# A recommendation network on one core: output layer with the activations stationary, one store, and the feature steps of the next part some strips earlier

## The chip, the cores and the metric

The kernel runs on one core of a Trainium2 chip. The metric is the device time of one execution in microseconds (us); the median of three runs is compared. The profile and the trace come from one more execution, taken by the hardware profiler.

## The reference

2048 samples, each with 13 dense numbers and 26 table indices. All in float32:

```python
fm = emb_table[arange(26), cat_idx]              # 26 rows of 128 for each sample
h = relu(dense_x @ Wd1 + bd1)                    # 13 -> 512
h = relu(h @ Wd2 + bd2)                          # -> 256
dense = relu(h @ Wdf + bdf)                      # -> 128
Z = concatenate([fm, dense[:, None, :]], axis=1) # 27 x 128
S = einsum('bie,bje->bij', Z, Z)
x = concatenate([S[:, iu, ju], dense], axis=-1)  # the 351 pairs i < j, and dense
x = relu(x @ Wt1 + bt1)                          # 479 -> 1024
x = relu(x @ Wt2 + bt2)                          # -> 1024
x = relu(x @ Wt3 + bt3)                          # -> 512
x = relu(x @ Wt4 + bt4)                          # -> 256
y = sigmoid(x @ Wo + bo)                         # -> 1
```

## The kernel before

**Layers.** The batch is worked in 8 parts of 256 samples (`PARTS`). Activations lie transposed, features on the 128 partitions and the 256 samples of a part along the free axis. Each number is kept as two rounded halves (a high and a low one), and a product is three matmuls, high by high, high by low, low by high (lines 729 to 733). A *strip* is 128 output columns of a layer. A part has 22 strips, called s0 to s21 here: t1 has 8 (12 matmuls of 256 columns each), t2 8 (24 matmuls), t3 4 (24), t4 2 (12). ScalarE (ACT) evacuates a strip with the relu and writes the high half, VectorE (DVE) makes the low half from it (lines 628 to 639 and 548 to 561). Two accumulators take turns (`ACCS`), so a strip waits until the last but one has been split (lines 690 to 696).

**Features.** GpSimd (POOL) gathers the table rows, 26 indirect DMAs of 128 rows for each tile of 128 samples, 16 tiles in all (lines 490 to 500). There are two buffers of a tile (`SLOTS`), so tile t waits until tile t-2 is flipped. A part has two tiles (k = 0 and 1; tiles 2 and 3 are those of part 1). For each tile there is a *flip* (TensorE (PE) transposes 16 and then 10 blocks of 128x128 into banks of PSUM, four blocks a bank; lines 743 to 763) and four *pair* steps of 64 small matmuls (line 779). The transposes of a bank wait for the gathers of their own four categories, the last bank of a tile for categories 24 and 25. DVE copies the even banks out and ACT the odd ones (lines 578 to 585 and 665 to 672). Four banks are there, so a bank waits for the copy of the one four before. Then come two *regroup* steps for the whole part (8 and 5 transposes, line 762) and two *stack* steps (4 transposes each, line 793), whose results ACT and DVE bring as x to the next part's t1. "dense" (lines 676 and 597) brings in the fourth block of x.

**The order of the work.** It is one list, `STEPS`, which all engines walk through in the same order (loops at lines 540, 613 and 684). For each part, `mixed` (line 156) takes the 22 strips and weaves the 16 feature steps of the following part between them: `NEXT_AT` (lines 150 to 153) gives for each step its *place*, the number of the strip that it stands before (22 is behind the last). At the end stands ("out", part). The last part (line 170) has strips and "out" only.

**Weights.** t2's weights (8 pieces) are loaded as float32 through two raw buffers, converted by ACT and split by DVE during part 0 (step "piece", lines 653 to 664 and 566 to 577). A load waits until the piece two before has been split (line 467). The pieces go to three slots; a piece from the fourth on waits for the strip that used its slot and for the store of the split piece to memory (lines 658 to 662, 455 to 458). In later parts the pieces that aren't held are loaded back (lines 478 to 482). In part 0 the pieces stand at places 1, 3, 5 and 9 to 13 (line 162).

**Output layer.** "out" (lines 735 to 742) takes an accumulator: two matmuls (each two instructions) with a column of Wo as the stationary side and 256 columns of h4 moving, one row of results. ACT makes the sigmoid of 256 numbers on one partition, waits for the store of the part before (line 643), and stores the row (line 647). SyncE (SP) waits for all eight stores at the end (line 484).

Of the kernel before, what the change touches and what calls it, by code (L numbers as in the profile page):

```python
# [12 lines left out]
P = 128  # L13
# [3 lines left out]
CHUNK = 256  # L17
# [69 lines left out]
def strips_of(part, *layers):  # L87
    return [("strip", part, layer, m) for layer in layers for m in t2_order(part, layer)]
# [60 lines left out]

NEXT_AT = [(6, 8, 9, 10, 11, 12, 14, 15, 16, 17, 18, 19, 20, 21, 22, 22) for _ in PARTS]  # L150

NEXT_AT[0] = (9, 10, 12, 13, 14, 15, 19, 20, 21, 22, 22, 22, 22, 22, 22, 22)
NEXT_AT[1] = (8, 9, 10, 11, 12, 13, 15, 16, 17, 18, 19, 20, 21, 21, 22, 22)


def mixed(part, following):
    strips = strips_of(part, "t1", "t2", "t3", "t4")
    steps = [[s] for s in features(following, 0) + features(following, 1) + regroups(following)] + stacks(following)
    inserted = list(zip(NEXT_AT[part[0] // CHUNK], steps))
    if part == PARTS[0]:  # L160

        places = [2 * m + 1 for m in range(T2_SLOTS)] + [9 + m for m in range(8 - T2_SLOTS)]
        inserted += [(n, piece("t2", m)) for m, n in enumerate(places)]
    return woven(strips, *inserted) + [("out", part)]


STEPS = first_part()
for one, following in zip(PARTS, PARTS[1:]):
    STEPS += mixed(one, following)
STEPS += strips_of(PARTS[-1], "t1", "t2", "t3", "t4") + [("out", PARTS[-1])]  # L170

HALVES = {"flip": (range(0, 4), range(4, len(FLIPS))), "regroup": (range(0, 2), range(2, len(REGROUPS)))}


KINDS = ("spread", "stack", "acc", "split", "piece", "bank", "unit", "tile", "dense")


def counts(step):
    kind = step[0]
    split = kind in ("spread", "stack") or (kind == "strip" and step[2] not in ("df", "t4"))  # L180
    return {"spread": int(kind == "spread"), "stack": int(kind == "stack"),
            "acc": int(kind in ("strip", "out")), "split": int(split),
            "piece": int(kind == "piece"),
            "bank": len(HALVES[kind][step[-1]]) if kind in HALVES else 0,
            "unit": int(kind == "pair" and step[4] == 1), "tile": int(kind == "flip" and step[-1] == 1),
            "dense": int(kind == "dense")}
# [79 lines left out]
def dlrm(nc, xT, idx, table, ident, w1, w, biases, wo, bo, out):  # L266
    ctx = ExitStack()
    with ctx:
# [25 lines left out]
        wo_s = sb("wo_s", [P, 2])  # L294
        bo_s = sb("bo_s", [1, 1])
        row_of = sb("row_of", [P, TILES, CATS], U32)
        y = sb("y", [1, CHUNK])

# [34 lines left out]
        stack_high = sem("stack_high")  # L333
        acc_read = sem("acc_read")
        high_dense = sem("high_dense")
        odd_bank_read = sem("odd_bank_read")
# [3 lines left out]
        stack_done = sem("stack_done")  # L340
        acc_done = sem("acc_done")
        bank_done = sem("bank_done")
        unit_done = sem("unit_done")
# [4 lines left out]
        wide_x_raw, wide_w_raw = feats_flat[:, 0:B], feats_flat[:, B:B + 512]  # L348
        stacks_in = [unit[:, b].rearrange("p (h w) -> p h w", h=2) for b in range(2)]
        products = [unit[:, u, 0:UNIT * CATS].rearrange("p (g i) -> p i g", i=CATS) for u in range(2)]  # L350

# [94 lines left out]
        def _(sp):  # L446
# [36 lines left out]

            sp.wait_ge(y_out, 16 * len(PARTS))

# [117 lines left out]
        def _(act):  # L603
# [6 lines left out]

            nc.scalar.activation(y[0:1, 0:1], bo_s[0:1, 0:1], ACT.Sigmoid)

            for at, step in enumerate(STEPS):
# [26 lines left out]
                if kind == "out":  # L640
                    part = step[1][0] // CHUNK
                    if part:
                        act.wait_ge(y_out, 16 * part)
                    nc.scalar.activation(y[0:1, :], result_at(step, number)[0:1],
                                         ACT.Sigmoid, bias=bo_s[0:1, 0:1]).then_inc(acc_read, 1)
                    act.wait_ge(acc_read, number + 1)
                    act.dma_start(out[columns(step)].rearrange("b o -> o b"), y[0:1, :]
                                  ).then_inc(y_out, 16)
                if kind == "rest":
# [26 lines left out]
                if kind == "dense":  # L676
                    act.wait_ge(acc_read, dense_made(step[1]))
                    nc.scalar.activation(x[:, 0, 3, :], dense[:, columns(step)], ACT.Copy).then_inc(high_dense, 1)

        @block.tensor  # L680
        def _(pe):
            pe.wait_ge(constants_in, 16 * 4)

            for at, step in enumerate(STEPS):
# [50 lines left out]
                if kind == "out":  # L735

                    h4_at = max(n for n in range(at) if STEPS[n][0] == "strip" and STEPS[n][2] == "t4")
                    pe.wait_ge(acc_read, SO_FAR[h4_at + 1]["acc"])
                    for k in range(2):
                        mm = nc.tensor.matmul(result[0:1], wo_s[:, k:k + 1], h4[:, k, :],  # L740
                                              start=(k == 0), stop=(k == 1))
                    mm.then_inc(acc_done, 1)
                if kind in HALVES:
                    if kind == "regroup":

                        pe.wait_ge(even_unit_read, upto(now["unit"], odd=False))
                        pe.wait_ge(odd_unit_read, upto(now["unit"], odd=True))
# [48 lines left out]


# [34 lines left out]
```

## Time and profile before

| | us |
|---|---|
| median of 3 runs | 620.27 (619.99 to 624.17) |
| profiled execution | 621.15 |
| its span, first to last instruction | 619.30 |
| PE busy with matmuls | 566.2 (91%) |
| POOL busy | 397.5 (64%) |
| ACT / DVE busy | 241.4 / 215.8 |

Busy shares are of the span. The profile names PE matmul, PEld weight load, DVE VectorE, ACT ScalarE, POOL GpSimd, SP SyncE; L762 is line 762 of the kernel. A releaser is what ended a wait. "issue" is time in which the engine waited for nothing that the profile shows.

### The profile page before, as it was taken

To read this page: it belongs to the slowest core of one execution; us is meant where nothing else is said; L and a number is where in the kernel's file an instruction comes from. 1 tells how busy PE (TensorE), PEld (TensorE's weight loads), DVE (VectorE), ACT (ScalarE), POOL (GpSimd) and SP (SyncE) were. 2 spreads that over 40 slices of the span, in tenths; PEclk is the share of its full clock that TensorE was granted. 3 is DMA by queue.
4 is the path that set the end of the run, shared out by engine and by line. 5 is a ranking of instruction groups with operands and counts; after the bars stand their busy time and mean duration, and the time that the engine had idled before them with its cause. 6 is when DMAs were issued, how large, how long until landed. Compare 5 with 4: busy or idle time off the path is not lost.

```text
span 619.3 us, 18116 instructions
## 1 busy us (share of the span) xinstructions
PE 566.2 (91%) x8112; PEld 535.1 (86%) x8112; DVE 215.8 (35%) x493; ACT 241.4 (39%) x506; POOL 397.5 (64%) x421
## 2 busy tenths in 40 slices
PE   0997268989899999899999999999999999999998
PEld 0675258989698999899999999999989999999997
DVE  6764435533341224221432234132413143223111
ACT  1773423534342434242443344244424243434222
POOL 5777777777777777777777777777777777000000
PEclk9999659999999999999999999999999999999999
DMA  6645657895339333764357434933385336500430
GB/s 128 158 114 120 156 89 208 299 373 143 56 53 312 68 55 54 188 192 56 54 116 264 56 56 56 321 56 55 52 238 142 56 53 158 180 3 1 147 126 0
DMA packets 35445, 77.64 MB, mean 125 GB/s; under 512 B 7990, under 2 KB 23870, under 8 KB 30582
## 3 DMA queue, kind: packets, MB, share of 16 engines
q0 software_dynamic: 13312, 27.29, 27.7%
q1 hardware_dynamic: 21496, 49.01, 22.6%
q8 instruction: 64, 1.05, 0.7%
q10 hardware_dynamic: 562, 0.20, 0.2%
q14 instruction: 11, 0.09, 0.0%
HBM read 68.08 MB, written 8.40 MB: 123 GB/s over the span
## 4 chain that ended last, share of the span: by engine, by line
PE 87%; DVE 4%; DMA 3%; issue 3%; ACT 2%; SPq 0%; DVEq 0%
PE acc L730 68%; PE bank L762 9%; PE unit L779 8%; DVE wt L575 2%; DMA raw<-w_t 2%; PE unit L793 2%; PE acc L740 1%; DMA feats<-xT 1%; ACT wt L664 1%; DVE feats L584 1%; DVE rows L584 0%; ACT h L638 0%; ACT acc L639 0%; PE bank L703 0%; DVE feats L506 0%
## 5 line engine op out<-in xcount | busy, mean ns | idle before, releaser
L498 POOL DMA_INDIRECT gathered<-table,row_of x416 | 396.8, 954 | 129.8 <-issue 126.5
L730 PE MATMUL acc<-h,wt 128*128 128x256 f32 (+1 forms) x2232 | 298.2, 290 | 3.6 <-DVE h L560 1.7
L730 PEld LDWEIGHTS acc<-h,wt 128*128 128x128 f32 x2232 | 277.8, 191 | 10.0 <-DVE h L560 2.5
L638 ACT ACTIVATE h<-acc,bias 128x256 fp32r<-128x256 f32 (+1 forms) x104 | 51.1, 491 | 235.0 <-PE acc L730 235.0
L560 DVE TENSOR_TENSOR h<-acc,h 128x256 fp32r<-128x256 f32 (+1 forms) x104 | 46.3, 445 | 272.3 <-ACT acc L639 254.7
L730 PE MATMUL acc<-x,wt 126*128 126x256 f32 (+2 forms) x768 | 97.3, 287 | 2.5 <-DVE h L557 2.5
L730 PEld LDWEIGHTS acc<-x,wt 126*128 126x128 f32 (+2 forms) x768 | 94.2, 194 | 6.2 <-issue 3.1
L779 PE MATMUL unit<-feats 128*27 128x26 f32 x4096 | 53.0, 194 | 10.4 <-issue 7.8
L779 PEld LDWEIGHTS unit<-feats 128*27 128x27 f32 x4096 | 44.5, 106 | 20.8 <-issue 9.3
L762 PE MATMUL bank<-eye,gathered 128*128 128x128 f32 x416 | 52.1, 276 | 11.2 <-ACT feats L671 10.7
L671 ACT ACTIVATE feats<-bank 128x512 f32<-128x512 f32 (+1 forms) x56 | 56.1, 1096 | 6.9 <-PE bank L762 6.7
L762 PEld LDWEIGHTS bank<-eye,gathered 128*128 128x128 f32 x416 | 46.9, 142 | 12.3 <-issue 12.0
L584 DVE COPY feats<-bank 128x512 f32<-128x512 f32 (+1 forms) x56 | 55.1, 1055 | 0.3 <-PE bank L762 0.3
L633 ACT ACTIVATE h<-acc 128x256 fp32r<-128x256 f32 x64 | 24.5, 384 | 63.5 <-PE acc L730 63.4
L557 DVE SCALAR_TENSOR_TENSOR h<-acc,h 128x256 fp32r<-128x256 f32 x64 | 27.1, 424 | 61.8 <-ACT h L633 61.8
L639 ACT ACTIVATE acc<-acc,bias 128x256 f32<-128x256 f32 (+1 forms) x104 | 47.5, 457 | 0.0
L730 PE MATMUL acc<-h,wt_fourth 128*128 128x256 f32 x336 | 43.7, 286 | 1.0 <-issue 1.0
L730 PEld LDWEIGHTS acc<-h,wt_fourth 128*128 128x128 f32 x336 | 41.2, 191 | 1.3 <-issue 1.1
L575 DVE SCALAR_TENSOR_TENSOR wt<-raw,wt 128x256 fp32r<-128x256 f32 (+1 forms) x74 | 26.2, 419 | 24.6 <-ACT wt L664 24.6
L664 ACT ACTIVATE wt<-raw 128x1024 fp32r<-128x1024 f32 (+1 forms) x19 | 19.3, 1027 | 17.6 <-DMA raw<-w_t 17.6
L584 DVE COPY rows<-bank 128x104 f32<-128x104 f32 (+5 forms) x96 | 17.7, 205 | 15.8 <-PE bank L762 14.8
L703 PE MATMUL bank<-wt 128*128 128x512 f32 x16 | 5.3, 458 | 14.6 <-DVE wt L537 14.6
(46 smaller groups left out, 189.2 us busy)
## 6 DMA issues: line engine op xcount, KB each, us to landing
wt<-split_t SPq DMA_DIRECT2D x21, 1024.0 KB, 7.5
raw<-w_t SPq DMA_DIRECT2D x17, 512.0 KB, 5.4
split_t<-wt SPq DMA_DIRECT2D x8, 1024.0 KB, 10.9
wt_fourth<-split_t SPq DMA_DIRECT2D x8, 1024.0 KB
gathered<-table,row_of POOLq DMA_INDIRECT x416, 3.4
raw<-w_d SPq DMA_DIRECT2D x1, 512.0 KB
feats<-xT SPq DMA_DIRECT2D x4, 104.0 KB
rows<-idx SPq DMA_DIRECT2D x1, 208.0 KB, 2.7
```

Source lines behind the costliest of these rows:

```text
L498: nc.gpsimd.indirect_dma_start(gathered[:, t % SLOTS, c, :], None, table, bass.IndirectOffsetOnAxis(row_of[:, t, c:c + 1], 0)).then_inc(ga ...
L557: nc.vector.scalar_tensor_tensor(parts[1], given, 0.0, parts[0].bitcast(F32), ALU.max, ALU.subtract).then_inc(low_y, 1)
L560: nc.vector.tensor_tensor(parts[1], given, parts[0].bitcast(F32), ALU.subtract).then_inc(low_y, 1)
L575: final_low = nc.vector.scalar_tensor_tensor(low[:, some], given[:, some], 1.0, high[:, some], ALU.mult, ALU.subtract)
L584: final_copy = nc.vector.tensor_copy(to, given)
L638: nc.scalar.activation(parts[0], source, ACT.Relu, bias=b)
L639: nc.scalar.activation(source, source, ACT.Relu, bias=b).then_inc(acc_read, 1)
L664: nc.scalar.activation(piece_target(number, 0), piece_raw(number), ACT.Copy).then_inc(high_w, 1)
L671: final_copy = nc.scalar.activation(to, given, ACT.Copy)
L730: mm = nc.tensor.matmul(result, strip[0:height, a, k, :], given[0:height, b, k, :], start=(n == 0 and (a, b) == (0, 0)), stop=(n == len(bl ...
L762: mm = nc.tensor.transpose(bank[:, number % BANKS, q * P:(q + 1) * P], source, eye[:])
L779: mm = nc.tensor.matmul(unit[J * s:J * s + FEATS, u, v * CATS:(v + 1) * CATS], one, one[:, 0:CATS], start=True, stop=True)
```

## The change

- "out" of a part moves to place 1 of the next part (`out_of`); only the last part's stays at the end. It no longer takes an accumulator: its 2 columns of sums lie in the fourth feature bank, so it waits until that bank has been read, and the next flip waits for the sigmoid.
- h4 becomes the stationary side: for each of two halves of 128 samples and two blocks of h4 a matmul with one moving column (Wo), 128 samples on the partitions. The sigmoid works on 128 x 2. The results of all parts stay in y (128 x 16). At the very end PE transposes y to 16 x 128, ACT copies it out, and one store goes out. bo comes on 128 partitions.
- `NEXT_AT` has one row for all parts but the first: second flip at places 14 and 14 instead of 14 and 15, its pairs a place earlier, regroups at 19 and 19 instead of 20 and 21, stacks at 20 and 21 instead of 22 and 22. The row of its own that part 1 had is dropped. In part 0 the second flip goes from 19 and 20 to 16 and 16, what follows it from 21 and 22 to places 17 to 22.
- In part 0 the third piece of t2 goes from place 5 to place 8.

```diff
-NEXT_AT = [(6, 8, 9, 10, 11, 12, 14, 15, 16, 17, 18, 19, 20, 21, 22, 22) for _ in PARTS]
-
-NEXT_AT[0] = (9, 10, 12, 13, 14, 15, 19, 20, 21, 22, 22, 22, 22, 22, 22, 22)
-NEXT_AT[1] = (8, 9, 10, 11, 12, 13, 15, 16, 17, 18, 19, 20, 21, 21, 22, 22)
+NEXT_AT = [(6, 8, 9, 10, 11, 12, 14, 14, 15, 16, 17, 18, 19, 19, 20, 21) for _ in PARTS]
+
+NEXT_AT[0] = (9, 10, 12, 13, 14, 15, 16, 16, 17, 18, 18, 19, 20, 20, 21, 22)
+
+
+def out_of(part):
+
+    number = PARTS.index(part)
+    return [(1, [("out", PARTS[number - 1])])] if number else []
...
-    inserted = list(zip(NEXT_AT[part[0] // CHUNK], steps))
+    inserted = out_of(part) + list(zip(NEXT_AT[part[0] // CHUNK], steps))
     if part == PARTS[0]:
 
-        places = [2 * m + 1 for m in range(T2_SLOTS)] + [9 + m for m in range(8 - T2_SLOTS)]
+        places = [1, 3] + [6 + m for m in range(2, 8)]
         inserted += [(n, piece("t2", m)) for m, n in enumerate(places)]
-    return woven(strips, *inserted) + [("out", part)]
+    return woven(strips, *inserted)
...
-STEPS += strips_of(PARTS[-1], "t1", "t2", "t3", "t4") + [("out", PARTS[-1])]
+STEPS += woven(strips_of(PARTS[-1], "t1", "t2", "t3", "t4"), *out_of(PARTS[-1])) + [("out", PARTS[-1])]
...
-        y = sb("y", [1, CHUNK])
+        y = sb("y", [P, len(PARTS), CHUNK // P])
+        y_rows = sb("y_rows", [B // P, P])
...
+        out_sums, out_rows = bank[:, 3, 0:CHUNK // P], bank[0:B // P, 2, 0:P]
...
                 if kind == "out":
-                    part = step[1][0] // CHUNK
-                    if part:
-                        act.wait_ge(y_out, 16 * part)
-                    nc.scalar.activation(y[0:1, :], result_at(step, number)[0:1],
-                                         ACT.Sigmoid, bias=bo_s[0:1, 0:1]).then_inc(acc_read, 1)
-                    act.wait_ge(acc_read, number + 1)
-                    act.dma_start(out[columns(step)].rearrange("b o -> o b"), y[0:1, :]
-                                  ).then_inc(y_out, 16)
+
+                    part = now["out"]
+                    act.wait_ge(out_done, part + 1)
+                    nc.scalar.activation(y[:, part, :], out_sums, ACT.Sigmoid, bias=bo_s[:]).then_inc(out_read, 1)
...
+            act.wait_ge(y_turned, 1)
+            nc.scalar.activation(y_rows[:], out_rows, ACT.Copy).then_inc(y_rows_set, 1)
+            act.wait_ge(y_rows_set, 1)
+            act.dma_start(out.rearrange("(r p) o -> r (p o)", p=P), y_rows[:]).then_inc(y_out, 16)
...
                     pe.wait_ge(acc_read, SO_FAR[h4_at + 1]["acc"])
-                    for k in range(2):
-                        mm = nc.tensor.matmul(result[0:1], wo_s[:, k:k + 1], h4[:, k, :],
-                                              start=(k == 0), stop=(k == 1))
-                    mm.then_inc(acc_done, 1)
+
+                    pe.wait_ge(even_bank_read, upto(now["bank"], odd=False))
+                    pe.wait_ge(odd_bank_read, upto(now["bank"], odd=True))
+                    for h in range(CHUNK // P):
+                        for k in range(2):
+                            mm = nc.tensor.matmul(out_sums[:, h:h + 1], h4[:, k, h * P:(h + 1) * P], wo_s[:, k:k + 1],
+                                                  start=(k == 0), stop=(k == 1))
+                    mm.then_inc(out_done, 1)
                 if kind in HALVES:
+                    if kind == "flip" and now["out"] and step[2:] == (0, 0):
+
+                        pe.wait_ge(out_read, now["out"])
...
+            pe.wait_ge(out_read, len(PARTS))
+            nc.tensor.transpose(out_rows, y[:].rearrange("p c h -> p (c h)"), eye[:]).then_inc(y_turned, 1)
```

## Rows read from the trace of the kernel before

**Rows 1.** The page's head and its first part: busy time, share, instructions.

```profile
span 619.3 us, 18116 instructions
...
PE 566.2 (91%) x8112; PEld 535.1 (86%) x8112; DVE 215.8 (35%) x493; ACT 241.4 (39%) x506; POOL 397.5 (64%) x421
```

**Rows 2.** Waits of PE over the span: total us, times, longest us.

```profile
PE unit L779 <- issue: 7.8, 5, 1.9
...
PE acc L730 <- issue: 2.5, 2, 1.5
```

**Rows 3.** The chain that ended last, in order of time: start us, us, what.

```profile
207.47 1.75 PE bank L762 x16
...
260.69 1.83 issue
...
368.45 8.83 PE acc L730 x72
...
403.68 1.75 PE bank L762 x16
405.43 2.87 PE acc L730 x24
...
412.92 3.07 PE acc L730 x24
416.65 3.07 PE acc L730 x24
...
431.65 1.06 PE unit L793 x8
432.71 0.95 PE acc L740 x4
...
461.32 1.03 issue
```

**Rows 4.** Timeline of POOL: last gathers of tiles 3, 5 and 15 (start, us).

```profile
136.37 0.94 POOL L498 DMA_INDIRECT gathered<-table,row_of  x1 [0.30 <-issue]
...
201.44 0.95 POOL L498 DMA_INDIRECT gathered<-table,row_of  x1 [0.30 <-issue]
...
526.99 0.95 POOL L498 DMA_INDIRECT gathered<-table,row_of  x1 [0.30 <-issue]
```

**Rows 5.** The gathers' line by itself.

```profile
DMA to landing us min/median/max: 2.4/3.4/7.9
```

**Rows 6.** Timeline of ACT in part 0: conversions of t2's third and seventh piece.

```profile
103.19 1.06 ACT L664 ACTIVATE wt<-raw 128x1024 fp32r<-128x1024 f32 x1 [1.66 <-DMA raw<-w_t]
...
127.71 1.06 ACT L664 ACTIVATE wt<-raw 128x1024 fp32r<-128x1024 f32 x1 [4.04 <-DMA raw<-w_t]
```

**Rows 7.** Timeline of PE in part 0: s7; s15 to s18; the stacks.

```profile
106.18 1.70 PE L730 MATMUL acc<-x,wt 128*128 128x256 f32 x12 [2.20 <-DVE h L557]
...
136.36 11.78 PE L730 MATMUL acc<-h,wt 128*128 128x256 f32 x96
...
164.94 1.06 PE L793 MATMUL unit<-eye,rows 128*126 128x128 f32 x8 [1.60 <-DVE rows L584]
```

**Rows 8.** Lines L740 and L762: weight loads, ns min/median/max, first and last start.

```profile
L740 PEld LDWEIGHTS acc<-h,wo_s x32: 79/82/83, 165.9 to 616.7; 128*1 128x1 f32 x32
...
L762 PEld LDWEIGHTS bank<-eye,gathered x416: 138/141/231, 51.9 to 541.3; 128*128 128x128 f32 x139
```

**Rows 9.** Timelines of ACT and DVE in part 6: bank copies of a flip.

```profile
536.72 2.10 ACT L671 ACTIVATE feats<-bank 128x512 f32<-128x512 f32 x2
...
537.18 2.10 DVE L584 COPY feats<-bank 128x512 f32<-128x512 f32 x2
```

**Rows 10.** Timeline of PE ahead of part 0: both halves of tile 0's flip.

```profile
52.15 3.41 PE L762 MATMUL bank<-eye,gathered 128*128 128x128 f32 x26
```

**Rows 11.** Timeline of the end: the last sigmoid and its store.

```profile
617.35 0.47 ACT L644 ACTIVATE y<-acc,bo_s 1x256 f32<-1x256 f32 x1 [1.21 <-PE acc L740]
617.85 0.23 ACTq L647 DMA_DIRECT2D out<-y  x1
```

More of the change, by code:

```diff
@@ L169 @@
     STEPS += mixed(one, following)
-STEPS += strips_of(PARTS[-1], "t1", "t2", "t3", "t4") + [("out", PARTS[-1])]
+STEPS += woven(strips_of(PARTS[-1], "t1", "t2", "t3", "t4"), *out_of(PARTS[-1])) + [("out", PARTS[-1])]
 HALVES = {"flip": (range(0, 4), range(4, len(FLIPS))), "regroup": (range(0, 2), range(2, len(REGROUPS)))}
-KINDS = ("spread", "stack", "acc", "split", "piece", "bank", "unit", "tile", "dense")
+KINDS = ("spread", "stack", "acc", "split", "piece", "bank", "unit", "tile", "dense", "out")
 def counts(step):
@@ L181, in counts @@
     return {"spread": int(kind == "spread"), "stack": int(kind == "stack"),
-            "acc": int(kind in ("strip", "out")), "split": int(split),
+            "acc": int(kind == "strip"), "out": int(kind == "out"), "split": int(split),
             "piece": int(kind == "piece"),
@@ L294, in dlrm @@
         wo_s = sb("wo_s", [P, 2])
-        bo_s = sb("bo_s", [1, 1])
+        bo_s = sb("bo_s", [P, 1])
         row_of = sb("row_of", [P, TILES, CATS], U32)
-        y = sb("y", [1, CHUNK])
+        y = sb("y", [P, len(PARTS), CHUNK // P])
+        y_rows = sb("y_rows", [B // P, P])
         split_t2 = nc.dram_tensor("split_t2", (8, P, 2048), F32, kind="Internal").ap()
@@ L334, in dlrm @@
         acc_read = sem("acc_read")
+        out_read = sem("out_read")
+        y_rows_set = sem("y_rows_set")
         high_dense = sem("high_dense")
@@ L341, in dlrm @@
         acc_done = sem("acc_done")
+        out_done = sem("out_done")
+        y_turned = sem("y_turned")
         bank_done = sem("bank_done")
@@ L482, in _ @@
                 sp.dma_start(t2_bits[k], split_t2[m]).then_inc(t2_in[k], 16)
-            sp.wait_ge(y_out, 16 * len(PARTS))
+            sp.wait_ge(y_out, 16)
         @block.gpsimd
@@ L609, in _ @@
             act.wait_ge(constants_in, 16 * 4)
-            nc.scalar.activation(y[0:1, 0:1], bo_s[0:1, 0:1], ACT.Sigmoid)
+            nc.scalar.activation(y[:, 0, 0:1], bo_s[:], ACT.Sigmoid)
             for at, step in enumerate(STEPS):
@@ L820 @@
         "wo": np.asarray(L0_rec_Wo).reshape(2, P).T,
-        "bo": np.asarray(L0_rec_bo).reshape(1, 1),
+        "bo": np.repeat(np.asarray(L0_rec_bo).reshape(1, 1), P, axis=0),
     }
```

## The prediction

> **What bounds the kernel now.** I read the page's head first [rows 1]: in a span of 619.3 us GpSimd (POOL) is busy 64%, with 416 indirect gathers almost alone. The waits of TensorE (PE) come second [rows 2]: behind the weight conversions of the first 110 us PE hardly waits for another engine; what is left is mostly "issue", seven holes of up to 1.9 us inside a stream of matmuls. So from there on the kernel is a queue of PE work, and the chain of waits [rows 3] gives the price of each piece of it: 8.83 us for six t1 strips, 2.87 for a strip of t2 or t3 (half of it for one of t4), 1.75 for the 16 transposes of a flip's first half (0.109 each), 3.73 for a pair step with the strip behind it (412.92 to 416.65), 1.06 for both stacks, 0.95 for "out". One part takes some 65 us.
>
> Third comes the second resource, which the share of 64% hides. The gathers of tiles 3, 5 and 15 issue their last at 136.37, 201.44 and 526.99 us, each gather 0.30 us behind the end of the one before [rows 4]: POOL never waits for PE, and from 201.44 to 526.99 it needs 325.6 us for five parts, 65.1 each, as much as PE. A gather lands 2.4 to 7.9 us after its issue, 3.4 in the median [rows 5]. The second flip of a part therefore can't end before its tile's last gather has landed, whatever PE saves. Only the last two transposes of a flip (0.22 us) hang on that last gather.
>
> **The change part by part** (s0 to s21 are the strips of a part, "place n" stands before strip n; minus is faster than the profiled execution).
>
> *t2's third piece, place 5 to 8.* ScalarE (ACT) waits 1.66 us for the piece's load, until 103.19, with the evacuation of s5 behind it in its order [rows 6]. PE waits for the VectorE (DVE) split behind that, 2.20 us before s7 [rows 7]. With the conversion behind s7 the evacuations of s5 and s6 run at once: minus 2.2. What is queued behind it now is t2's strips: its low half comes some 2.5 us later (the conversion behind s7, which ends at about 105.3), and on SyncE's queue the loads of pieces 4 and 6, and the store of this piece, follow from it. Piece 6 was converted at 127.71 right after a wait of 4.04 us for its load [rows 6]; I let it land 1 us earlier, at 126.5, and then s12's evacuation waits behind it and s14 for about a microsecond. That gives back 0.2 (0 to 2.2): place 16 comes at 137.2 instead of 139.2 (s15 starts at 136.36 [rows 7], plus 2.87).
>
> *The rest of part 0.* The second flip moves from places 19 and 20 to 16. Its first half ends at 137.2 + 1.75 = 138.95, banks 5 and 6 follow, and the last two transposes wait for the gather issued at 136.37. The stores of the split pieces run beside it, so I take neither the median nor the worst landing but 5.6 us: 142.0, done at 142.2. Behind it: four strips 11.5, four pairs at 3.73 - 2.87 = 0.86 3.4, 13 regroup transposes 1.4, two t4 strips 2.9, stacks 1.06 + 0.2 for a second start, and 1.0 before the first stack: the wait of 1.60 that stood there [rows 7] loses the 1.43 of the t4 strip now in between, but the copies it waits for now stand behind the split of s19 on DVE (0.2 at least). Sum 21.4, so the part ends at 163.6; before it was 164.94 + 1.06 = 166.0. Together with the piece: minus 2.4 (minus 4.5 with the median landing, minus 0.5 with the worst).
>
> *Into part 1.* "out" (0.95) stood between the last stack and t1, and hid the split of the second stack; now t1 opens at once and waits some 0.55 for it in this one part (ACT and DVE need about 1.6 us for it, the t1 matmuls ahead of its block 1.1; in the other parts a strip of t4 stands between). Then "out" behind s0. Net 0.55 + 0.7 - 0.95 = plus 0.3.
>
> *The cost of the new out.* Four matmuls with 256 moving columns go; eight come with a 128-column load and one moving column. No row shows that pair. Loads last 82 ns with one column and 141 with 128 [rows 8], so 128 columns stream in some 59 ns: from below 8 x 0.059 = 0.47. From above: a transposed 128x128 block, the same load with 128 moving columns, comes every 0.109 us [rows 3]: 0.87 with the one moving column costing as much as 128. I take the middle, 0.7 with the start (both ends stay for the range; loads that don't overlap at all would be 8 x 0.141 = 1.13). So minus 0.25 a part.
> The Trainium skill ("TensorE: Matmul & The Clock Gate", section LDWEIGHTS) states a load time of the columns divided by 1.2 in ns, 107 ns for 128. By that the eight loads alone are an estimate of 0.85 us, and nearly all of the gain is gone; the difference of the two load rows, 59 ns, speaks for a shorter one, but those are durations of instructions that overlap others, so it is kept as a rival below.
>
> *Moved up steps, parts 1 to 6.* Two stacks apart from each other start twice and together once: some 0.2 us come, and as much goes, the gap between the last t4 strip and the stack behind it. Stacks at 20 and 21 have a t3 strip (2.87) and a t4 strip above them, under which DVE's regroup copies and ACT's stack copies end; the next t1 finds its x. Their price now is nothing either, since "out" hid it. Regroups back to back at 19 fill four banks, no wait.
> Flips back to back at 14 are a cost: seven banks through four buffers. In the last such part the first two odd copies of ACT run 536.72 to 538.82 and the even ones of DVE from 537.18 to 539.28 [rows 9], the first half having ended at 537.70; banks 5, 6 and 7 would each wait for one of these, and end at about 539.15 instead of 538.79: plus 0.4. Back-to-back flips do stand once in the old trace, 26 transposes in 3.41 us against 2.84 [rows 10], of which 0.16 is the last one's tail: again 0.4 (0 where the landing hides it, 0.75 if ACT must first evacuate a strip twice). Six parts, so plus 0.4 in part 1 and plus 2.0 in parts 2 to 6.
> Does the gather hold part 1? The old place 15 is at 207.47, so place 14 at 207.47 - 2.87 = 204.6; less 2.1 it is 202.5, first half to 204.25, and the tile lands at 201.44 + 3.4 = 204.84: it just doesn't. From there on PE's parts are as long as POOL's or longer, so later landings don't hold it either, unless holes go (rival 1 and 4).
>
> *Waits removed and added on ACT.* Seven row stores, their issue and the wait for the store before leave ACT's queue; ACT is no bound, nothing gained. The output bias comes on 128 partitions instead of one, as wo does already: nothing. Flips that come earlier release POOL earlier, which doesn't wait: nothing. The new wait of "out" for h4 has a t1 strip (1.44) above it, and the sigmoid's read of the bank has five strips before the flip that waits for it: nothing.
>
> *The end.* Old: matmuls 0.95, sigmoid 0.47, store issued at 617.85 [rows 11]. New: loads 0.8, a two-column sigmoid 0.2 (estimated from the 0.47 of 256 columns), a transpose 0.35, a copy 0.25, handing over 0.2: the store starts 0.35 later (0 to 0.8).
>
> Sum: -2.4 + 0.3 + 0.4 - 6 x 0.25 + 2.0 + 0.35 = -0.85, rounded to -0.8. The profiled execution took 621.15 (span 619.3 and 1.85 around it) and would take 620.35; the median of the runs shown is 620.27, 0.88 lower, so the forecast is **619.5 us**.
>
> **The rivals.**
> 1. *The holes go.* Two "issue" holes (1.83 and 1.03 us [rows 3]) lie in parts 2 to 5, behind the point where part 1 is tied to its gather. They sit in PE's own stream and may fall elsewhere. Without them 619.5 - 2.9 = 616.6. For: nothing orders them by a semaphore. Against: the instructions stay nearly the same in number, and seven came last time. Chance 0.2.
> 2. *The gather takes what PE gains (slower).* If the last gather of tile 5 lands as late as the worst, 7.9 us, part 1's flips end at 201.44 + 7.9 + 0.2 = 209.5. With the strip between them not yet done, that compares with 207.47 + 1.09 + 1.75 - 2.87 = 207.44 before: plus 2.1 instead of minus 1.7, and 619.5 + 3.8 = 623.3. It decides from a landing later than some 4.2 us, and loses the whole gain from about 6. For: the earlier PE is, the nearer t2's own loads of 1 MB come to these gathers. Against: half of all gathers whose landing shows land within 3.4. Chance 0.12.
> 3. *The loads set the pace of out*: 0.109 a load as with the transposes, 0.97 with the start; each of 6 parts loses the 0.25, the end and part 1's opening too: 619.5 + 7 x 0.27 = 621.4. This is the way the Trainium skill's page points. Chance 0.1.
> 4. *PE runs down to the last gather.* No holes, flips hidden behind the landings, out at 0.47: PE would wait for the last gather, landing at 530.4. Behind it lie (prices of [rows 3]) two t2, four t3 and two t4 strips 20.1, pairs 3.4, regroups and stacks 2.7, then part 7 with 8 t1 strips at 1.44, 12 of 2.87, 2 of 1.43, out and a wait before t4, 50.3, and from there to the end of the span 4.0: 530.4 + 0.2 + 80.5 = 611.1, which is 612.1 as a median. With a landing at 534.9 it is 616.6. That is the floor. Chance 0.08.
> 5. *The piece's wait only moves*: pieces 4 to 7 run in a chain of loads from the moved one, and s14 and s15 lose all 2.2 again; but the gather of tile 3 holds PE in that part anyway, so 620 to 621. Chance 0.05, inside the range.
>
> **How the numbers follow.** The forecast's own case has 0.45 and lies within 2 us of it (617.5 to 621.5), from the ends of the out (0.47 to 0.87 in seven places) and flip prices. The range reaches below to rival 1 and the upper half of rival 4 (616.6), above to rival 2 with its 623.3: 615 to 624; outside stay the lower half of rival 4 and, above, prices at their ends that add up, less than 2 in 10. Faster by over 1% (about what a measurement of this kernel can tell) means under 614.1: the lower part of rival 4, and rival 1 with cheap flips and outs, 0.11. Slower by over 1% means above 626.5, beyond the price of every rival alone: 0.04. Within 1%: 0.85.
>
> **What would show it.** Right: PE's wait before s7 in part 0 gone; a wait of PE at the last two transposes of part 0's second flip near 140 to 144; gathers still back to back with the last issue at 527.0; parts 2 to 6 within 0.5 us of their old length apart from holes; flips of 26 transposes in about 3.2 us; out at 0.5 to 0.9; the store issued 0.35 later behind the last t4 strip. Wrong: parts shorter than 64.7 us (stack or out transitions were dearer than I read them), a POOL that stops, out above 1.1, or waits at the stacks in every part.

## The result, and the profile after

The changed kernel took 616.78 us (median of 20 runs, 615.41 to 620.01) against 622.50 for the kernel before in 20 runs (616.98 to 627.82): ratio 0.9930, 95% interval 0.9909 to 0.9951, some 4.3 us. A second set of 12 runs gave 0.9937 (0.9905 to 0.9970). The ratios here and below, unlike the medians, count only the runs of each kernel within 1.5% of its fastest in the same set. So it is faster by 0.7%, inside the predicted range and within 1% of no change, as forecast, but the gain is some 3.5 us more than in the likeliest case. The 20 runs of the kernel before, of which the first three are those shown at first, have a median 2.2 us above that of the three, and they spread over 11 us, those of the changed kernel over 5.

The profiled execution took 616.88 us, its span is 615.0 (before 621.15 and 619.3). In the page of the profile after, the first rows answer to [rows 1]:

```profile
span 615.0 us, 18176 instructions
...
PE 564.8 (92%) x8145; PEld 538.5 (88%) x8145; DVE 214.7 (35%) x493; ACT 239.6 (39%) x507; POOL 396.9 (65%) x421
...
q8 instruction: 65, 1.06, 0.7%
...
PE 44%; POOL 40%; issue 13%; DMA 1%; ACT 1%; DVE 1%; DVEq 0%
```

The third line is the DMA queue that brings the instructions (packets, MB, share); it is needed further down. The last line is the chain that ended last, by engine. In the page of the kernel before the same line was:

```profile
PE 87%; DVE 4%; DMA 3%; issue 3%; ACT 2%; SPq 0%; DVEq 0%
```

POOL, which isn't in the chain before, is now 40% of it: followed back from the end, the chain leaves PE at a wait for a gather in part 3 and is a chain of gathers from there to the start. That is not 40% of lost time; it says that PE has come level with the gathers.

The timeline of PE shows where they meet (start, us, engine, line, operation, idle before and releaser). First part 0, from a hole in one of its pair steps (124.54) over its second flip (136.00) to the opening of part 1 (the last two waits of it), then the second flip in part 1:

```profile
124.54 0.23 PE L799 MATMUL unit<-feats 128*27 128x26 f32 x2 [1.98 <-issue]
...
136.00 1.91 PE L782 MATMUL bank<-eye,gathered 128*128 128x128 f32 x16
138.19 1.17 PE L782 MATMUL bank<-eye,gathered 128*128 128x128 f32 x8 [0.28 <-ACT feats L679]
139.97 0.44 PE L782 MATMUL bank<-eye,gathered 128*128 128x128 f32 x2 [0.61 <-DMA gathered<-table,row_of]
...
159.65 0.63 PE L813 MATMUL unit<-eye,rows 128*126 128x128 f32 x4 [0.69 <-issue]
...
163.89 0.62 PE L743 MATMUL acc<-x,wt 120*128 120x256 f32 x3 [0.68 <-DVE x L557]
164.34 0.95 PE L757 MATMUL bank<-wo_s,h 128*128 128x1 f32 x8
165.15 7.44 PE L743 MATMUL acc<-x,wt 128*128 128x256 f32 x60
...
199.99 1.91 PE L782 MATMUL bank<-eye,gathered 128*128 128x128 f32 x16
202.17 1.07 PE L782 MATMUL bank<-eye,gathered 128*128 128x128 f32 x8 [0.28 <-ACT feats L679]
204.74 0.44 PE L782 MATMUL bank<-eye,gathered 128*128 128x128 f32 x2 [1.50 <-DMA gathered<-table,row_of]
```

Each flip is 16 transposes, then eight that wait 0.28 us for a bank, then the last two, held by their gathers until 139.97 and 204.74. Tile 5's last gather was issued at 201.32, so it landed 3.4 us later. The new "out" takes 0.81 us (164.34 to 165.15) and has a wait of 0.68 for the stack's split ahead of it in this part. A later part shows what the others look like; the chain, in order of time (start, us, what):

```profile
372.90 1.75 PE bank L782 x16
374.65 2.86 PE acc L743 x24
377.51 1.09 PE bank L782 x10
...
393.35 5.96 PE acc L743 x48
400.14 1.04 ACT feats L679
401.32 1.36 PE bank L782 x10
...
438.16 1.75 PE bank L782 x16
```

From one first flip to the next it is 438.16 - 372.90 = 65.26 us, the length of a part before (from t1's begin at 368.45 to the end of "out" at 432.71 + 0.95 it is 65.2 in [rows 3]). The later parts have not become shorter. What the two profiles differ by is there when t1 of part 2 begins, in the timelines of PE before and after:

```profile
234.82 5.42 PE L730 MATMUL acc<-x,wt 128*128 128x256 f32 x43
...
230.94 1.60 PE L743 MATMUL acc<-x,wt 128*128 128x256 f32 x12
```

### The profile page after: what moved, and what is told of

It reads as the page before. It is cut to its first block, busy times and chain, and to the rows that moved or that the text cites. A ratio compares the mean times of both kernels' runs of the same rounds, so it can differ in the third digit from the quotient of the medians.

```text
span 615.0 us, 18176 instructions
## 1 busy us (share of the span) xinstructions
PE 564.8 (92%) x8145; PEld 538.5 (88%) x8145; DVE 214.7 (35%) x493; ACT 239.6 (39%) x507; POOL 396.9 (65%) x421
## 4 chain that ended last, share of the span: by engine, by line
PE 44%; POOL 40%; issue 13%; DMA 1%; ACT 1%; DVE 1%; DVEq 0%
POOL gathered L510 40%; PE acc L743 36%; PE unit L799 3%; PE bank L782 3%; DMA gathered<-table,row_of 1%; PE bank L757 1%; PE unit L813 1%; ACT feats L679 1%; ACT h L650 0%; DVE feats L518 0%; ACT acc L651 0%; DVE feats L517 0%; ACT h L647 0%; DVE h L572 0%; DVE prods L525 0%
## 5 line engine op out<-in xcount | busy, mean ns | idle before, releaser
L743 PE MATMUL acc<-x,wt 126*128 126x256 f32 (+2 forms) x768 | 99.0, 287 | 1.4 <-DVE x L557 1.3
L782 PE MATMUL bank<-eye,gathered 128*128 128x128 f32 x416 | 53.4, 278 | 15.5 <-ACT feats L679 12.4
```

Of the source, the lines that this page charges most:

```text
L743: mm = nc.tensor.matmul(result, strip[0:height, a, k, :], given[0:height, b, k, :], start=(n == 0 and (a, b) == (0, 0)), stop=(n == len(bl ...
L782: mm = nc.tensor.transpose(bank[:, number % BANKS, q * P:(q + 1) * P], source, eye[:])
```

## The experiments

Theory A: all of the gain is won in parts 0 and 1, and cut off there by the gathers; the parts behind have their old length. The rivals: the later parts are shorter, by the output layer or by the places; the spread of the runs comes from one place of the old order. Each difference is against the kernel before in the same set, as a ratio with its interval; the medians of the kernel before in the four sets were 621.57 (e1 to e4), 622.01 (e5 to e8), 620.32 (e9 to e11) and 620.70 us (e12). Kernels of different sets are compared by their ratios.

**The parts of the change, one by one.**

```diff
 # e1_piece: the kernel before, with
-places = [2 * m + 1 for m in range(T2_SLOTS)] + [9 + m for m in range(8 - T2_SLOTS)]
+places = [1, 3] + [6 + m for m in range(2, 8)]
 # e2_steps: the kernel before, with both new rows of NEXT_AT and without the row of part 1
 # e3_out: the changed kernel, with the old three rows of NEXT_AT and the old places of the pieces
 # e4_no_piece: the changed kernel, with the old places of the pieces
```

> The kernel before with the move of t2's third piece alone (places 1, 3, 8 to 13). Theory (the gain is won in part 0 and cut off by the gather of tile 5): PE's 2.2 us wait ahead of s7 is gone, t2 begins some 1.6 to 2.2 us earlier, no flip waits for a gather since the flips stand late, and the whole of it reaches the end: 1.5 to 2.2 us faster than before. Rival (the gain comes from shorter parts 1 to 6): the piece gives nothing that lasts, within 0.5 us of before.

> The kernel before with the new places of the feature steps alone; out stays behind s21. Theory: part 0 ends some 2.5 us earlier, but out now stands right behind the last t4 strip and PE waits for h4 each time, as the old end shows it (0.66 us), and flips back to back cost 0.5: some 7 x 0.66 + 6 x 0.5 - 2.5 - 7 x 0.2, about 2 to 5 us slower than before. Rival: parts get shorter by the new order itself, 2 to 4 us faster.

> The changed output layer (h4 stationary, at place 1 of the next part, one store) with the old places of steps and pieces. Theory: out itself gains 0.15 us a part (0.80 against 0.95), but nothing hides the stack's split any more ahead of t1, some 0.5 us in each of 7 parts, and the end is 0.6 longer: 2 to 4 us slower than before. Rival: the output layer is the gain, 1 to 4 us faster than before.

> The changed kernel with t2's pieces at their old places. Theory: part 0 comes 1.6 to 2.2 us later, but PE's waits for the last gathers of tiles 3 and 5 (0.6 and 1.5 us) take most of that up: at most 1 us slower than the changed kernel. Rival: the whole 1.6 to 2.2 us are lost.

| kernel | median us | ratio to before | 95% interval |
|---|---|---|---|
| piece alone (e1) | 618.09 | 0.9950 | 0.9914 to 0.9987 |
| places alone (e2) | 625.20 | 1.0066 | 1.0035 to 1.0097 |
| output layer alone (e3) | 624.47 | 1.0064 | 1.0029 to 1.0099 |
| places and output layer (e4) | 615.85 | 0.9931 | 0.9901 to 0.9961 |

The places alone and the output layer alone each lose 4 us, and the two together win 4. The timeline of PE at the end of part 2 of e2 shows why the places need the new output layer:

```profile
297.07 1.68 PE L729 MATMUL acc<-h,wt 128*128 128x256 f32 x12
299.40 1.02 PE L739 MATMUL acc<-h,wo_s 128*1 128x256 f32 x4 [0.66 <-ACT h L634]
300.35 8.91 PE L729 MATMUL acc<-x,wt 128*128 128x256 f32 x72
```

With the stacks moved up, "out" stands right behind the last t4 strip and waits 0.66 us for its evacuation, in each of the parts 1 to 6. And the same place in e3:

```profile
302.29 1.06 PE L814 MATMUL unit<-eye,rows 128*126 128x128 f32 x8 [0.18 <-issue]
303.53 0.59 PE L744 MATMUL acc<-x,wt 128*128 128x256 f32 x3 [0.18 <-DVE x L612]
304.33 1.44 PE L744 MATMUL acc<-x,wt 126*128 126x256 f32 x9 [0.20 <-DVE x L558]
305.61 0.95 PE L758 MATMUL bank<-wo_s,h 128*128 128x1 f32 x8
```

With "out" moved away, t1 stands right behind the stacks and waits for dense and for the stack's split, where the old "out" used to stand. Their parts 2 to 6 are 66.2 to 67.9 us long. In the old order each of the two steps hid the other's wait; the change is worth something only when both move. This is as expected, in e1 and e4 too: the piece alone gains (more than expected, 0.5% with a wide interval), and within the whole change it gives nothing (0.9931 without it, 0.9930 with it). In the profile without it (e4) PE comes to the last two transposes of part 1's flip 0.28 us before the gather lands; in the first profile after it came 1.3 us earlier than here, and waited 1.50 us.

```profile
204.79 0.44 PE L782 MATMUL bank<-eye,gathered 128*128 128x128 f32 x2 [0.28 <-DMA gathered<-table,row_of]
```

**The tie to the gathers.**

```diff
 # e5_flips_apart: the changed kernel, with
-NEXT_AT = [(6, 8, 9, 10, 11, 12, 14, 14, 15, 16, 17, 18, 19, 19, 20, 21) for _ in PARTS]
+NEXT_AT = [(6, 8, 9, 10, 11, 12, 14, 15, 16, 17, 18, 18, 19, 19, 20, 21) for _ in PARTS]
 # e6_gather24_after (the changed kernel) and e7_gather24_before (the kernel before), with
-                for c in range(CATS):
+                for c in range(CATS if t < SLOTS else CATS - 2):
 # and the last bank of a flip waiting for the first gather into its buffer only
 # e8_part0_late: the changed kernel, with
-NEXT_AT[0] = (9, 10, 12, 13, 14, 15, 16, 16, 17, 18, 18, 19, 20, 20, 21, 22)
+NEXT_AT[0] = (9, 10, 12, 13, 14, 15, 19, 20, 21, 22, 22, 22, 22, 22, 22, 22)
```

> The changed kernel with the second flip's halves at 14 and 15 again (its pairs at 16, 17, 18, 18) in parts 1 to 6. Theory A (PE's time is tied to the gathers in parts 0 and 1, which swallows what was lost before; the length of later parts is unchanged): the second half's wait for the gather (1.5 us in part 1) goes, and the 0.5 us of back-to-back flips in each part: 1 to 4 us faster than the changed kernel, 613 to 616. Rival B (the places themselves make the issue holes rarer): slower or the same as the changed kernel, with no wait at the gathers either.

> The changed kernel without the gathers of the last two categories from tile 2 on (28 of 416 left out, old rows are flipped in their place), so that POOL runs some 2.5 us a tile ahead. Theory A: no flip waits for a gather any more, some 1.5 to 2.5 us come off the fastest runs, and the spread of the runs grows towards that of the kernel before (13 us), since nothing holds PE to one time. Rival B: no wait, but the spread stays as narrow as in the changed kernel (some 5 us).

> The kernel before without the same 28 gathers. Both theories: nothing in the kernel before waits for a gather after part 0's features, so within 1 us of before, if the 28 gathers don't disturb PE by themselves. If they do (issue holes from DMA traffic), faster by some us.

> The changed kernel with the feature steps of part 0 at their old, late places (second flip at 19 and 20, the rest at 21 and 22). Theory A: part 0 ends some 4 us later, as before, part 1's flip comes behind its gather without a wait, which gives 1.5 to 2 of it back, so 1.5 to 3 us slower than the changed kernel, and the runs spread more, as before. Rival B (part 0's places hardly matter, the later parts hold the gain): within 1 us of the changed kernel with the same narrow spread.

| kernel | median us | ratio to before | 95% interval |
|---|---|---|---|
| flips apart (e5) | 612.45 | 0.9866 | 0.9819 to 0.9912 |
| 24 of 26 gathers, changed kernel (e6) | 614.82 | 0.9891 | 0.9845 to 0.9936 |
| 24 of 26 gathers, kernel before (e7) | 619.65 | 0.9985 | 0.9947 to 1.0023 |
| part 0's steps late (e8) | 617.57 | 0.9946 | 0.9912 to 0.9980 |

Leaving 28 gathers out does nothing that can be measured for the kernel before. The median of the changed one is 2 us lower without them; by the times alone that isn't shown, since the intervals of e6 and of the changed kernel overlap, but the profile of e6 has no wait for a gather any more and begins part 2 at 228.89 us, 2.0 us earlier. So the changed kernel waits for gathers, and the old one doesn't. Taking the halves of the second flip apart again lowers the ratio from 0.9930 to 0.9866, some 4 us, about as much as the change itself gave; with six runs of e5 the two intervals just touch. The timeline of PE in part 1 of e5 shows the strip that now stands between them:

```profile
200.97 1.91 PE L782 MATMUL bank<-eye,gathered 128*128 128x128 f32 x16
202.64 3.12 PE L743 MATMUL acc<-h,wt 128*128 128x256 f32 x24
205.59 1.25 PE L782 MATMUL bank<-eye,gathered 128*128 128x128 f32 x10
```

Neither the gather nor a bank holds the second half any more: the strip covers both waits. In the profile the parts 2 to 6 come to 64.7 to 65.1 us, against 65.3 to 66.7 in the first profile after and 65.3 to 65.6 in the second (e12). So part of this gain, unlike that of the change, lies in the later parts.

Half of theory A fell here. It said that the tie keeps the runs together, so that e6 would spread like the kernel before; e6's six runs lie within 3.2 us. And e8, expected 1.5 to 3 us slower, can't be told from the changed kernel (its runs spread over 8 us). In its profile part 1's flip still waits 1.04 us for the gather; but the late places had lost nothing for this wait to give back, for part 1 begins at 161.63 us, and at 161.89 in the first profile after. What the places of part 0 are worth is therefore not shown.

```profile
204.43 0.44 PE L782 MATMUL bank<-eye,gathered 128*128 128x128 f32 x2 [1.04 <-DMA gathered<-table,row_of]
```

**Where the spread comes from.** e3 and e7 had shown a granted clock of 0.5 to 0.8 around 160 to 176 us, so a third theory put the spread on the bunched steps at the end of the old part 0.

```diff
 # e9_part0_row: the kernel before, with
-NEXT_AT[0] = (9, 10, 12, 13, 14, 15, 19, 20, 21, 22, 22, 22, 22, 22, 22, 22)
+NEXT_AT[0] = (9, 10, 12, 13, 14, 15, 16, 16, 17, 18, 18, 19, 20, 20, 21, 22)
 # e10_both: as e5, and
-NEXT_AT[0] = (9, 10, 12, 13, 14, 15, 16, 16, 17, 18, 18, 19, 20, 20, 21, 22)
+NEXT_AT[0] = (9, 10, 12, 13, 14, 15, 16, 16, 17, 17, 18, 18, 19, 19, 20, 21)
 # e11_before_again, e12_after_again: unchanged
```

> The kernel before with the new row of part 0 alone (second flip at 16 and 16, the rest at 17 to 22). Theory C (with the old row PE waits several times close together at the end of part 0, and in some runs its granted clock falls to 1.2 GHz there, as in the profiles of e3 and e7 at 160 to 176 us, which spreads the runs and lifts the median; with the new row it doesn't fall): runs within some 5 us of each other instead of 11 to 13, the median 2 to 4 us below that of before, the fastest run no faster than the fastest of before by more than 1.5. Rival (the spread comes from the later parts, which keep their old row here): spread of 10 us and a median within 1 us of before.

> The changed kernel with the second flip's halves apart (as in e5) and part 0's row ended as in the other parts (pairs at 17, 17, 18, 18, regroups at 19, stacks at 20 and 21). Theory: PE's two waits around part 0's stacks (0.69 and 0.68 us) go, and part 1 starts 1.4 us earlier than in e5; its second half then comes about when tile 5's last gather lands, so 0.5 to 1.4 us faster than e5, 611 to 612. Rival: the gather holds part 1 and all of it is lost: the time of e5, 612.5.

> The kernel before unchanged, for a second profile of it and as a control of the comparison. Theory C: same time as before within its interval; if the profiled run is one of the slower ones (over 621), its granted clock falls below 1 between 155 and 180 us or PE has issue holes of some us more; if it is one of the faster (under 618), neither.

> The changed kernel unchanged, for a second profile. Theory A (all of the gain stands when part 2 begins, because part 1's second flip comes at the landing of tile 5's last gather whatever was lost before): part 2's t1 begins between 229.5 and 231.5 us, as in the first profile (230.94) and in the variants with both new rows, against 232.7 to 241.5 in the profiles of kernels with the old output layer; from there to the end 382 to 385 us in both. Rival (the gain lies behind part 2 as well): the rest is 2 us or more shorter than that, or part 2 begins later than 232.

| kernel | median us | ratio to before | 95% interval |
|---|---|---|---|
| part 0's new row alone (e9) | 618.37 | 1.0017 | 0.9979 to 1.0055 |
| flips apart and part 0 as the others (e10) | 613.87 | 0.9906 | 0.9874 to 0.9937 |
| before again (e11) | 619.88 | 0.9996 | 0.9952 to 1.0039 |
| after again (e12) | 615.75 | 0.9937 | 0.9905 to 0.9970 |

The third theory isn't borne out. By the ratio part 0's new row alone changes nothing; the median of all its runs is 1.95 us below that of the kernel before (618.37 against 620.32), and they spread over 7.3 us, between the 5 that the theory asked for and the 10 of e11, so an effect on the spread isn't excluded. But the granted clock falls in the profile of e9 too (0.80 over 108 to 112 us, 0.76 over 128 to 132), and in that of e11, one of 621.60 us, it is 1.00 from 160 to 176. What the second profile of the kernel before shows instead, in the timeline of PE in part 0:

```profile
106.53 1.82 PE L730 MATMUL acc<-x,wt 128*128 128x256 f32 x12 [2.85 <-DVE h L557]
108.14 4.46 PE L730 MATMUL acc<-h,wt 128*128 128x256 f32 x24
...
130.78 0.24 PE L779 MATMUL unit<-feats 128*27 128x26 f32 x3 [1.90 <-issue]
130.95 4.63 PE L730 MATMUL acc<-h,wt 128*128 128x256 f32 x24
...
136.40 3.13 PE L730 MATMUL acc<-h,wt 128*128 128x256 f32 x24
```

and the same stretches by time (PE, PEld, DVE, ACT and POOL busy, then the granted clock, share and rate of the DMA):

```profile
108.00:112.00 4.00, 4.00 (x23) 4.00 (x23) 0.42 (x1) 0.38 (x1) 3.08 (x4) 0.58 1.07 367
112.00:116.00 4.00, 4.00 (x38) 4.00 (x37) 2.44 (x3) 3.30 (x5) 3.08 (x4) 1.00 0.92 310
...
132.00:136.00 4.00, 4.00 (x76) 3.87 (x78) 1.67 (x5) 0.52 (x2) 3.03 (x3) 0.59 1.09 392
```

A t2 strip takes 3.1 us of busy time, and 4.5 behind a wait of 2 to 3 us, while the granted clock in those 4 us is 0.58 and 0.59, mostly its lower level of 1.2 GHz. So the wait ahead of s7 and the hole in the pairs cost their own length and 1.3 to 1.5 us more each time the clock falls, and it does so in some executions and not in others: in the first profile of the kernel before neither strip is slow, and the clock is 1.00 from 100 to 140 us. The changed kernel isn't spared: in e12 the strip behind the hole in the pairs takes as long, with a granted clock of 0.68 over 128 to 132 us.

```profile
127.53 4.46 PE L743 MATMUL acc<-h,wt 128*128 128x256 f32 x24
```

That accounts for a good part of the differences between profiles in part 0; why the executions of the changed kernel differ less is not settled.

e10 lies between e5 and the changed kernel and can't be told from either. Its two waits around part 0's stacks are gone, as expected, but its profile has two issue holes (1.51 and 1.32 us) in their stead, and part 2 begins at 230.03 us, as in e5 (230.19): nothing gained. e5 has the lowest ratio here, 0.9866.

The profiles side by side settle where the gain stands. Begin of t1 in parts 0, 1 and 2, and from the latter to the end of the span, in us:

| profile | part 0 | part 1 | part 2 | rest |
|---|---|---|---|---|
| before | 91.65 | 166.88 | 234.82 | 384.5 |
| before again (e11) | 91.27 | 170.63 | 237.32 | 382.5 |
| part 0's new row alone (e9) | 91.02 | 167.52 | 232.74 | 383.5 |
| piece alone (e1) | 93.62 | 168.09 | 233.49 | 381.2 |
| after | 89.14 | 161.89 | 230.94 | 384.1 |
| after again (e12) | 91.92 | 163.83 | 231.03 | 382.3 |
| after without the piece (e4) | 90.99 | 163.81 | 231.01 | 383.0 |
| part 0's steps late (e8) | 89.17 | 161.63 | 230.66 | 382.4 |
| 24 of 26 gathers, changed kernel (e6) | 90.98 | 162.11 | 228.89 | 381.8 |

The first three profiles of the changed order begin part 2 within 0.1 us of each other, and e8 some 0.3 us ahead of them, though they begin part 1 over a range of 2.2 us: in each the last two transposes of part 1's second flip come at the landing of tile 5's last gather, at 204.4 to 204.8. Without that gather (e6) part 2 begins 2 us earlier. In the two profiles of the kernel before it is 234.82 and 237.32. The changed ones still have "out" of part 1 ahead of them there (0.81), so the gain at that point is 3.0 to 5.6 us, and the rest has the same length in both, within the 3 us by which it varies anyway. The gain is won in part 0: from t1 to t1 and without "out" it takes 74.3 and 78.4 us in the two profiles before (the longer one with the two falls of the clock), 72.8 and 71.9 in the two after, which have neither the wait ahead of s7 nor that of 1.60 us at the stacks.

Not all of the first profile's lead is the change's. It opens part 0 at 89.14, 2.5 us ahead of the profile before, and the steps that the change moves come later; in e12 the same kernel opens at 91.92. The granted clock over 88 to 92 us (third number from the end) was 0.50 before and 0.76 after:

```profile
88.00:92.00 4.00, 2.50 (x12) 2.13 (x11) 2.09 (x10) 1.97 (x7) 3.08 (x4) 0.50 0.46 56
...
88.00:92.00 4.00, 3.11 (x18) 2.87 (x19) 2.08 (x5) 1.24 (x3) 3.08 (x4) 0.76 0.45 56
```

Part 1's wait for the gather took back what was left of that lead. The timeline of PE in the second profile after (e12) has the same tie:

```profile
203.59 1.07 PE L782 MATMUL bank<-eye,gathered 128*128 128x128 f32 x8 [0.28 <-ACT feats L679]
204.83 0.44 PE L782 MATMUL bank<-eye,gathered 128*128 128x128 f32 x2 [0.17 <-DMA gathered<-table,row_of]
```

204.83 against 204.74: one execution came early and waited 1.50 us, the other began its flip 1.4 us later and waited 0.17.

## Why the prediction was right or wrong

**The piece: right in kind, of no worth in the whole.** The wait of 2.20 us ahead of s7 [rows 7] is gone; t2 begins at 103.58 in the first profile, which opened early, and at 106.24 in e12, against 107.72 before. Of the 1.5 to 2 us that it brings, the gathers take all: e4.

**Part 0 and the gathers: right, with prices near, in part by luck.** t1 of part 1 began at 161.89 and 163.83 (163.6 predicted). In the first profile place 16 came at 136.00 (137.2), and the last two transposes waited for their gather until 139.97 (142.0: that gather landed 3.65 us after its issue, not 5.6); but that execution had opened 2.5 us early. In e12 place 16 came only at 139.3, about where it had been before, and no gather held it: the strip slowed behind the hole in the pairs had used up what the piece brings. In part 1 I said the gather would just not hold PE. It did, by 1.50 and 0.17 us, and that bounded the lead there: the flip ended at 204.93 against 207.44 worked out for the kernel before, 2.5 us, where I had 1.7. Nor was I right that no later landing holds PE: in part 3 a gather that landed 7.5 us after its issue cost 0.47. And one sum of this part is off: with the worst landing, 2.3 us behind 142.0, the minus 2.4 becomes minus 0.1, not minus 0.5.

**The later parts: right.** Flips back to back cost 0.5 a part, 0.4 predicted: in the chain above the flip begins when the strips end, at 393.35 + 5.96 = 399.31, and ends at 401.32 + 1.36 = 402.68, so 3.37 less 2.84. "out" takes 0.81 instead of 0.95; 0.7 was predicted. The part above takes 65.26 us against 65.22; in both pairs of profiles those of the parts 2 to 6 that have no hole and no wait for a gather take 65.2 to 65.8. The Trainium skill's rule ("TensorE: Matmul & The Clock Gate", section LDWEIGHTS; 107 ns for 128 columns) gives an estimate of 0.85 us for the eight loads. The trace agrees, with 0.81: here the Trainium skill was nearer than my middle of two rows.

**The end: right up to the store, 0.3 too little behind it.** Behind the last t4 strip, which ended at 615.65 and now ends at 610.72, the old kernel had 619.3 - 615.65 = 3.65 us and the new one has 615.0 - 610.72 = 4.28, so plus 0.6 instead of 0.35. The store itself starts 2.57 us behind the strip (613.29) instead of 2.20 [rows 11], 0.37 later, as predicted; the rest lies between the store's start and the end, 1.71 us instead of 1.45, which the sum had as unchanged. The timeline of the end answers to [rows 11]:

```profile
611.27 1.05 PE L757 MATMUL bank<-wo_s,h 128*128 128x1 f32 x8 [0.56 <-ACT h L647]
612.36 0.26 ACT L656 ACTIVATE y<-bank,bo_s 128x2 f32<-128x2 f32 x1 [1.14 <-PE bank L757]
612.68 0.28 PE L819 MATMUL bank<-eye,y 128*16 128x128 f32 x1 [0.35 <-ACT y L656]
612.99 0.27 ACT L689 ACTIVATE y_rows<-bank 16x128 f32<-16x128 f32 x1 [0.37 <-PE bank L819]
613.29 0.34 ACTq L691 DMA_DIRECT2D out<-y_rows  x1
```

**What failed is the sum's treatment of the issue holes and of the time around them.** It carried the 1.83 and 1.03 us of parts 2 to 5 [rows 3] over unchanged and left them to rival 1; behind part 1's flip the profile after has one hole of 0.59, so 2.3 us went that way. The other 1.2 us of the miss lie ahead of part 2, which the sum had 2.65 us earlier (2.4 - 0.3 - 0.4, and the 0.95 of "out" that no longer stands ahead of it) and which began 3.88 earlier, in an execution that had opened early. And it took one execution of the kernel before for the kernel: its part 2 begins at 234.82 us, in the second profile at 237.32, and the medians of later sets lie between 620.3 and 622.5. The time came out at rival 1's 616.6, partly for that rival's reason (the holes), partly because the kernel before loses more around them than its first three runs showed; that the two add up to this number is luck.

What the holes are, the traces do show. The queue of instructions brought 65 packets in the profile after, 16 KB each, for 16,638 recorded instructions of PE, so 256 to a packet. Behind the first 95 us the 14 profiles have 51 stops of PE by "issue" of over 0.35 us. Thirteen, 0.67 to 0.97 us long, stand ahead of a regroup or a stack at the end of part 0, one in each profile but e10's; the queue doesn't explain them. The other 38 lie a multiple of 256 PE instructions apart in the program, within one, and each ends 1.2 to 1.6 us after a packet of that queue has landed: in the profile after the packets landed at 123.15, 130.98, 188.50 and 519.81, and PE went on at 124.54, 132.45, 189.91 and 521.08. So, by their place and their time, PE waited there for its own next instructions. One of these places, in the second pair step of part 0, has a hole of 1.65 to 2.92 us in all 14 profiles; at the others the packet is late in some executions only. No run varied the fetching itself. That holes are rarer in the new order as a rule isn't shown: the profiles with both new rows and the new output layer have 0 to 0.8 us of them behind part 1's flip, the others 0 to 2.9.

Rival 2, the gather that takes what PE gains, is the right mechanism with the wrong sign of its end: it takes part of the gain (2 us by e6) and turned nothing slower. Rival 3's price of "out" at the loads' pace (0.97) and mine (0.7) lie on either side of the 0.81 measured; the difference is small. Rival 4 wasn't reached: part 6's second half began at 533.03, 6.8 us behind the issue of its last gather (526.27), and waited for a bank only. Rival 5 was right that a gather holds PE behind the piece, in part 1 above all; its own mechanism didn't show: in neither profile after do s14 or s15 wait for a piece.

## What to carry to other kernels

Two steps that hide each other's waits have to be moved together: alone each of them lost 4 us here, together they won 4. Where two streams have the same period (here PE and the gathers, 65 us a part), look at which of the two comes first at each meeting point: a gain ahead of such a point ends there, and a strip of other work between the waiting halves (e5) was worth about as much as the whole change. And when single executions spread by 2%, the difference of two profiles is not the difference of two kernels; several profiles with the begin of each stage side by side are.

## What the runs showed of the hardware that was not expected

Weight loads of 128 columns in float32 with one moving column come every 0.10 us (0.81 for eight), a sixth more than the 0.7 taken for them. A PE stream can stop for 0.4 to 2.9 us with nothing that the profile names ("issue"): 38 such stops in 14 profiles lie at multiples of 256 PE instructions and end 1.2 to 1.6 us after a packet of instructions has landed. After a stop of about 2 us the granted clock can fall to its lower level (0.58 and 0.59 over 4 us in e11), so that one strip takes 4.5 instead of 3.1 us of busy time; in the first profile after it stayed at 1.00 behind a stop of 1.98 us.
